# Attention values moved directly behind the scores, with transposes, projection, VectorE's batch work and the row scatters re-ordered

### Which function is being tuned?

```python
xn = _layernorm(x, axis=-1)
x = x + attn(xn, wqkv, wo, q_norm_w, k_norm_w) + ffn(xn, gate_w, expert_w)

def attn(x, ...):                       # B, T, C = 16, 512, 256; H, D = 16, 64
    q, k, v = (to_heads(t) for t in jnp.split(jnp.einsum('btc,oc->bto', x, wqkv), 3, axis=-1))
    q, k = _rope(_rmsnorm(q, q_norm_w), cos, sin), _rope(_rmsnorm(k, k_norm_w), cos, sin)
    s = jnp.einsum('bhtd,bhsd->bhts', q, k) * D ** (-0.5)
    p = softmax(jnp.where(causal, s, -jnp.inf))
    out = jnp.einsum('bhts,bhsd->bhtd', p, v).transpose(0, 2, 1, 3).reshape(B, T, H * D)
    return jnp.einsum('bte,ce->btc', out, wo)

def ffn(x, gate_w, expert_w):
    chosen = jnp.argmax(jnp.einsum('bsh,eh->bse', x, gate_w), axis=-1)
    return x + (the product of each row with expert_w[chosen])
```

### What was edited?

On PE the values product of u - 1 comes straight after the scores of u; before, an expert tile, the transposes `pt3` and `xs` and the first q/k/v tile stood between the two. `pt3` and, outside the last units, `xs` move to the end of the unit, in front of the next scores; the expert tile moves behind `pt0`, the transposes of k and q are split around `pt1.1`, and `qkv3` moves behind `pt2`. In the unit that transposes a new batch, projection and expert stand ahead of the q/k/v tiles. ACT and DVE follow that order: ACT runs softmax 0 and 1 back to back and also scales `prob` 3 within the unit, and DVE empties `o` right after it has scaled the first probabilities. DVE's batch work leaves the place between the row maxima and that scaling for the unit's end. Ranks are found one unit later, for the last group slots one unit earlier, and rows are scattered in two lots of four (of the last group in units that are two apart), not 3, 3 and 2. No computation is added or left out. `uses`, which repeats PE's order for the banks, and the split of `transpose_qk` into two calls are cut from the diff.

```diff
@@ -246,12 +246,15 @@
 
         def ranks_in(u):
 
-            return batch_of(u) // GROUP if live(u) and u % (GROUP * PAIRS) == PAIRS - 1 else None
+            if u == U - PAIRS - 1:
+                return G - 1
+            return batch_of(u) // GROUP if live(u) and u % (GROUP * PAIRS) == PAIRS and u < U - PAIRS else None
+
+        def first_in(u):
+            return ranks_in(u)
 
         def slots_in(u):
-            if u >= U - PAIRS:
-                return ranks_in(u - 1)
-            return ranks_in(u - 2)
+            return G - 1 if u == U - PAIRS - 1 else ranks_in(u - 1) if u < U - PAIRS - 1 else None
 
         @lru_cache(None)
         def sorted_tiles(u):
...
@@ -359,7 +374,7 @@
             return g_bank(u - 1, ("kt", "qt")[n])
 
         def pt_bank(u, k, part):
-            return g_bank(u + 1 if k == 3 else u, f"pt{k}.{part}")
+            return g_bank(u, f"pt{k}.{part}")
 
         def score_ps(u, k):
 
@@ -377,14 +392,13 @@
 
         def scatters(u):
 
-            for n in range(3):
-                g = slots_in(u - 1 - n)
+            for n in range(2):
+                g = slots_in(u - 2 - n)
                 if g is not None and g < G - 1:
-                    return g, range(3 * n, min(3 * n + 3, GT))
-            for n in range(3):
-                g = slots_in(u - n)
+                    return g, range(4 * n, 4 * n + 4)
+                g = slots_in(u - 1 - 2 * n)
                 if g == G - 1:
-                    return g, range(3 * n, min(3 * n + 3, GT))
+                    return g, range(4 * n, 4 * n + 4)
             return None
 
         def gathers(u):
...
@@ -636,15 +650,14 @@
                 if live(u):
 
                     pool.wait_ge(s_scaled_prob[1], u + 1)
-                if live(u) and pair_of(u) == STATS_PAIR and batch_of(u) + 1 < B:
+                if live(u) and pair_of(u) == NORM_PAIR and batch_of(u) + 1 < B:
                     row_deviations(batch_of(u) + 1)
                 if 0 <= u < E:
                     split_weights(u)
                 if live(u) and pair_of(u) in (0, START_PAIR):
                     start_rows(batch_of(u), pair_of(u))
-                found = ranks_in(u - 3) if u >= U - PAIRS else ranks_in(u - 2)
-                if found is not None:
-                    find_tiles(found)
+                if ranks_in(u - 2) is not None:
+                    find_tiles(ranks_in(u - 2))
                 if live(u + 2):
                     if live(u + 1):
...
@@ -753,65 +766,72 @@
             def unit(u):
                 now = tiles_now(u)
                 if live(u - 1):
-                    take_pt(u - 1, 2, 1)
-                    scale_probs(u - 1, 3)
+                    take_pt(u - 1, 3, 0)
+                if not tiles_now(u - 1):
+                    for i in sorted_tiles(u - 1):
+                        take_xs(u - 1, i)
                 if 0 <= u < 4:
                     high_weights(6 + u)
                 if 0 <= u < E:
                     split_weights(u)
                 if live(u):
                     softmax(u, 0)
-                for i in tiles_before(u):
-                    take_ys(u, i)
-                if live(u - 1):
-                    take_pt(u - 1, 3, 0)
-                if turns_x(u):
-                    for i in sorted_tiles(u):
-                        take_xs(u, i)
-                    take_xt(batch_of(u) + 1)
-                if live(u):
                     softmax(u, 1)
-                for i in sorted_tiles(u)[0:2] if not turns_x(u) else ():
-                    take_xs(u, i)
-                if live(u):
-                    softmax(u, 3)
-                if live(u + 2) and not turns_x(u):
-                    take_qkv(u + 2, 0)
                 if live(u - 1):
                     take_o(u - 1)
+                for i in now[0:2]:
+                    take_xs(u, i)
                 if turns_x(u):
+                    take_xt(batch_of(u) + 1)
+                if live(u):
+                    scale_probs(u, 0)
+                if turns_x(u):
+                    softmax(u, 3)
+                    softmax(u, 2)
+                    for i in tiles_before(u):
+                        take_ys(u, i)
+                if live(u + 2):
                     take_qkv(u + 2, 0)
+                    take_qkv(u + 2, 1)
+                if live(u) and not turns_x(u):
+                    softmax(u, 3)
+                if live(u):
+                    if u == 0:
+                        act.wait_ge(s_w_free, 4)
+                    take_pt(u, 1, 0)
+                if live(u) and not turns_x(u):
+                    softmax(u, 2)
+                if now:
+                    for i in tiles_before(u):
+                        take_ys(u, i)
                 for i in now[0:1]:
                     take_ys(u, i)
                 for i in now[2:3]:
                     take_xs(u, i)
                 if live(u):
-                    scale_probs(u, 0)
-                if live(u + 2):
-                    take_qkv(u + 2, 1)
-                if live(u):
-                    if u == 0:
-                        act.wait_ge(s_w_free, 4)
-                    take_pt(u, 1, 0)
-                    softmax(u, 2)
-                for i in now[1:3]:
-                    take_ys(u, i)
-                if live(u):
                     take_pt(u, 0, 0)
+                if not turns_x(u) and not now:
+                    for i in tiles_before(u):
+                        take_ys(u, i)
                 if live(u + 1):
                     take_qk(u + 1, 0)
                 if live(u):
                     take_pt(u, 1, 1)
                 if live(u + 1):
                     take_qk(u + 1, 1)
+                for i in now[1:3]:
+                    take_ys(u, i)
                 if u == -1:
                     high_weights(4)
                     high_weights(5)
                 if live(u + 2):
                     take_qkv(u + 2, 2)
+                if live(u):
+                    scale_probs(u, 3)
+                    take_pt(u, 2, 0)
+                    take_pt(u, 2, 1)
+                if live(u + 2):
                     take_qkv(u + 2, 3)
-                if live(u):
-                    take_pt(u, 2, 0)
 
             def high_weights(n):
                 dst, src, raw = tuple(weight_chunks())[n]
...
@@ -982,45 +1001,56 @@
                 now = tiles_now(u)
                 if live(u):
                     scores(u)
-                for i in tiles_before(u):
-                    expert(u, i)
-                if live(u - 1):
-                    transpose_probs(u - 1, 3, 0)
-                for i in sorted_tiles(u)[0:2]:
-                    transpose_xs(u, i)
-                if turns_x(u):
-                    transpose_xn(batch_of(u) + 1)
-                elif live(u + 2):
-                    qkv(u + 2, 0)
                 if live(u - 1):
                     values(u - 1)
                 if turns_x(u):
+                    transpose_xn(batch_of(u) + 1)
+                    project(u)
+                    for i in tiles_before(u):
+                        expert(u, i)
+                for i in now[0:2]:
+                    transpose_xs(u, i)
+                if live(u + 2):
                     qkv(u + 2, 0)
+                    qkv(u + 2, 1)
+                if live(u):
+                    transpose_probs(u, 1, 0)
+                if projection(u) and not turns_x(u):
+                    project(u)
+                if ranks_in(u) is not None:
+                    ranks(u)
+                if now:
+                    for i in tiles_before(u):
+                        expert(u, i)
                 for i in now[0:1]:
                     expert(u, i)
                 for i in now[2:3]:
                     transpose_xs(u, i)
-                if live(u + 2):
-                    qkv(u + 2, 1)
-                if live(u):
-                    transpose_probs(u, 1, 0)
-                if projection(u):
-                    project(u)
-                if ranks_in(u) is not None:
-                    ranks(u)
+                if live(u):
+                    transpose_probs(u, 0, 0)
+                if not turns_x(u) and not now:
+                    for i in tiles_before(u):
+                        expert(u, i)
+                if live(u + 1):
+                    transpose_qk(u + 1, 0)
+                if live(u):
+                    transpose_probs(u, 1, 1)
+                if live(u + 1):
+                    transpose_qk(u + 1, 1)
                 for i in now[1:3]:
                     expert(u, i)
-                if live(u):
-                    transpose_probs(u, 0, 0)
-                    transpose_probs(u, 1, 1)
-                if live(u + 1):
-                    transpose_qk(u + 1)
                 if live(u + 2):
                     qkv(u + 2, 2)
-                    qkv(u + 2, 3)
                 if live(u):
                     transpose_probs(u, 2, 0)
                     transpose_probs(u, 2, 1)
```

(131 more changed lines are left out.)

10 lines of the change are left out of this document (4 added, 6 removed).

### Where does the old version spend its time?

One profiled execution on the slowest core, in us unless ns is written; L12 is line 12 of the kernel. 1 busy time (PEld: TensorE's weight loads), 2 busy tenths in 40 slices (PEclk: granted clock), 3 DMA queues, 4 the chain that ended last, 5 costly groups with the idle time before them and its releaser, 6 DMA issues.

```text
span 1960.3 us, 51315 instructions
## 1 busy us (share of the span) xinstructions
PE 1919.6 (98%) x17288; PEld 1676.3 (86%) x17288; DVE 1709.1 (87%) x3916; ACT 1609.3 (82%) x5099; POOL 1393.5 (71%) x2063
## 2 busy tenths in 40 slices
PE   6999999999999999999999999999999999999996
PEld 5788888888888888888888888888888888888885
DVE  6988888888898888888888888989989888898875
ACT  5988888888888888888888888888888888888875
POOL 8878676587756867668775687767877668765854
PEclk9999999999999999999999999999999999999999
DMA  6110211112311132111321112211222212221245
GB/s 211 60 55 20 72 60 55 60 47 80 97 61 50 47 95 93 50 50 53 101 87 61 58 62 81 83 50 64 74 72 77 65 56 66 71 93 50 81 152 159
DMA packets 85138, 145.99 MB, mean 74 GB/s; under 512 B 9872, under 2 KB 63504, under 8 KB 84752
## 3 DMA queue, kind: packets, MB, share of 16 engines
q1 hardware_dynamic: 78736, 125.93, 19.8%
q0 software_dynamic: 6144, 16.79, 2.7%
HBM read 102.05 MB, written 40.63 MB: 73 GB/s over the span
## 4 chain that ended last, share of the span: by engine, by line
PE 94%; DVE 3%; issue 1%; POOL 1%; ACT 1%; DMA 0%; DVEq 0%; POOLq 0%; ACTq 0%
PE ps_g L844 43%; PE ps_g L966 14%; PE ps_g L977 14%; PE ps_s L925 10%; PE ps_g L906 6%; PE ps_g L925 2%; PE ps_s L920 2%; PE ps_g L871 1%; PE ps_g L920 1%; DVE neg_max L1159 1%; PE ps_g L853 1%; DVE prob L1171 0%; ACT prob L709 0%; POOL xn L592 0%; DMA xn<-y_dram,slot_i 0%
## 5 line engine op out<-in xcount | busy, mean ns | idle before, releaser
L562 POOL TENSOR_TENSOR qk_rot<-qk_cos,qk_sin 128x128 f32<-128x128 f32 x1024 | 443.1, 464 | 455.6 <-PE ps_g L906 402.5
L844 PE MATMUL ps_g<-w_qkv,xn_t 128*128 128x384 f32 (+1 forms) x3072 | 634.7, 350 | 2.4 <-DVE xn_t L1071 1.5
L844 PEld LDWEIGHTS ps_g<-w_qkv,xn_t 128*128 128x128 f32 x3072 | 522.3, 189 | 26.1 <-issue 22.6
L568 POOL TENSOR_TENSOR rms_inv<-ss,neg_half 128x8 f32<-128x8 f32 x256 | 425.9, 1664 | 0.0
L709 ACT ACTIVATE prob<-ps_s,neg_max 128x512 f32<-128x512 f32 (+2 forms) x768 | 418.6, 570 | 0.1
L717 ACT ACTIVATE prob_t<-ps_g 128x512 f32<-128x512 f32 (+2 forms) x768 | 394.0, 535 | 9.2 <-PE ps_g L966 7.7
L966 PE MATMUL ps_g<-ident,prob 128*128 128x128 f32 x2560 | 365.6, 273 | 6.5 <-DVE prob L1171 3.4
L573 POOL TENSOR_TENSOR qk_rot<-qk_rot,rms_inv 128x256 f32<-128x256 f32 x512 | 317.8, 642 | 20.0
L966 PEld LDWEIGHTS ps_g<-ident,prob 128*128 128x128 f32 x2560 | 299.9, 141 | 21.4 <-DVE prob L1171 5.9
L1159 DVE TENSOR_REDUCE neg_max<-ps_s 128x2 f32<-128x1024 f32 (+2 forms) x384 | 308.3, 859 | 0.0
L977 PE MATMUL ps_g<-prob_t,v 128*64 128x512 f32 (+3 forms) x2048 | 303.9, 439 | 4.2 <-ACT prob_t L717 3.5
(11 more groups left out here) (122 smaller groups left out, 3045.3 us busy)
## 6 DMA issues: line engine op xcount, KB each, us to landing
w_tile<-w_dram SPq DMA_DIRECT2D x120, 512.0 KB, 3.4
x_rows_s<-x_dram SPq DMA_DIRECT2D x120, 128.0 KB, 2.1
y_dram<-y_rows_s SPq DMA_DIRECT2D x120, 128.0 KB, 1.7
xin<-in_x SPq DMA_DIRECT2D x16, 512.0 KB, 4.0
out<-acc SPq DMA_DIRECT2D x15, 512.0 KB, 2.9
w_dram<-w_tile SPq DMA_DIRECT2D x8, 512.0 KB, 3.0
x_dram<-xn SPq DMA_DIRECT2D x2, 1920.0 KB, 17.6
y_back<-in_expert_t SPq DMA_DIRECT2D x8, 256.0 KB, 4.0
```

What stands on the lines that cost most here:

```text
L562: r = pool.tensor_tensor(rot[:, :, a, :], cos[:, :, a, :], sin[:, :, 1 - a, :], ALU.add)
L568: pool.tensor_tensor(rms_inv[:, ts[0]:ts[-1] + 1, :], ss[:, ts[0]:ts[-1] + 1, :], neg_half[:, :, :], ALU.pow).then_inc(s_pool_self, 1)
L844: r = pe.matmul(ps, lhs(a, c), rhs(b, c), start=(c == parts[0] and (a, b) == TERMS[0]), stop=(c == parts[-1] and (a, b) == TERMS[-1]))
```

### How fast was the old version?

| | |
|---|---|
| median of three runs | 1962.29 us (1962.26 to 1962.68) |
| profiled execution | 1962.05 us, its span 1960.3 us |
| PE busy | 1919.6 us (98%) |
| DVE busy | 1709.1 us (87%) |
| ACT busy | 1609.3 us (82%) |
| GpSimd (POOL) busy | 1393.5 us (71%) |
| granted TensorE clock | 0.997 of full speed |
| chain that ended last | PE 94%, DVE 3%, issue 1%, POOL 1%, ACT 1% |

### Faster or slower?

New time over old: 1.0132, so slower.

The changed kernel takes 1988.57 us (median of 4 runs, 1988.14 to 1988.83), the kernel before beside it 1962.49 us: a ratio of 1.0132, 95% interval 1.0114 to 1.0149, or 26 us slower. The profiled execution has a span of 1987.0 us and a granted clock of 0.995.

What follows compares the result with a forecast made beforehand. The prediction took TensorE to bound the kernel in the middle, with almost no visible waits to remove. It summed 1962 - 5 (middle) - 2.5 (tail) to about 1955 us, range 1938 to 1966.

Steps and rivals of the forecast that it cites:

- TensorE bounds, nearly no waits to remove: Middle of the kernel: TensorE busy 239.96 of 240 us, so only the order of matmul kinds inside busy time can gain.
- Leaving the scores costs the next group 0.2 us, which may be saved: Middle: matmuls right behind the 64-row scores pay about 0.2 us extra; if values pay nothing there, 22 us saved.
- the 5 us taken off for the middle: Middle: about 110 units could save 0.2 us each, 22 us; a quarter taken as likely, about 5 us.
- The second 0.2 us: Middle: the q/k/v tile behind the values product takes 1.25 us against 1.05 behind transposes; still paid after the change.
- The tail gives 2 to 3 us: Last units: earlier pt3 transposes and projection ahead of more expert work shorten TensorE's waits, 2 to 3 us off.
- The way to the other side: Middle: pt1 transposes and projection's bank come due sooner; VectorE 0.1 us late every unit gives about 1975 us; slower: 0.16.

### Why was the prediction wrong?

Forecast were 1955 us and a faster kernel; measured were 1988.57 us against 1962.49, 26 us slower.

**The main cause.** The new order takes away the time that TensorE's own work gave VectorE, and it hands the bank of the values output `o` to a user that comes sooner. Between the scores and the pt1 transposes (of probabilities that VectorE has to scale first) stood an expert tile, the pt3 and xs transposes, two q/k/v tiles and the values product; now only values and q/k/v stand there. Read from the traces, in plain units, those of 14.8 us in both kernels, pt1 starts 8.31 us after the unit's first mask matmul before and 6.99 after, while VectorE has finished the scaling at about 7.0 and 6.7: some 1.3 us of room became 0.3. The next user of `o`'s bank was 0.89 us behind VectorE's emptying of it; now it is the projection, 0.15 us behind. A plain unit still fits (14.78 and 14.77 us), with nothing to spare. VectorE's batch work (statistics, normalising, choosing experts, slots, adding expert rows), up to 2.6 us in one unit, and its work on a new x do not fit: behind the unit that chooses experts and adds their rows a unit takes 15.56 us instead of 14.79, the units that transpose a new x 16.86 and 16.41 instead of 15.74. In three further kinds of unit behind batch work pt1 is on time (7.00 to 7.04 us) and the projection is late, at 7.69 to 7.72 us instead of 7.43, waiting for `o`'s bank; in the unit of 15.56 us values, pt1 and projection are all late. Over units 16 to 111 the lengths grow by 16.6 us in all, over the first 16 by 4.9 and over units 112 to 126 by 5.9.

Runs show that it is the order and not the place of the batch work alone. With VectorE's batch work at its old place in the new order the kernel took 2038.16 us, with the turning unit put back as well 2028.99 us; with the batch work at the unit's end in the old order 2000.95 us. So:

```
us                      batch work between row maxima and scaling   batch work at the unit's end
order of before         1962                                        2001
changed order           2038                                        1989
```

Of the 2038, some 18 us come from one unit of 16 in which finding first tiles and slots then meet; 2020 would still be the worse place. Each order has its own better place, and the changed one loses 26 us even at its better one. When the expert tile was put back in front of pt1 (in the kernel with the turning unit put back, 1983.55 us), units behind batch work were no longer than plain ones, all 15.18 us, and their projections started at 8.05 to 8.18 us, never over 0.13 us behind a plain unit's. The tile was then missing in front of the k and q transposes, where every unit lost 0.43 us, and the kernel took 2014.12 us. No run gave the room back without taking it elsewhere.

**"TensorE bounds, nearly no waits to remove" was right** for plain units: same matmuls, same 14.8 us, though that they were full said nothing of how near the other engines stood.

**"Leaving the scores costs the next group 0.2 us, which may be saved" was wrong**, and with it the 5 us taken off for the middle. The expert tile's 0.91 us behind the scores against 0.71 elsewhere was read from the chain, which lays modelled ends end to end. From start to start the expert tile takes 0.82 us there and 0.80 behind transposes in the changed kernel, the scores 2.45 and 2.46 whatever follows them, values 2.30 both times. The second 0.2 us, of a q/k/v tile behind values (1.25 us against 1.05), turns round: from start to start that tile takes 1.15 us and the one behind transposes 1.22. The 0.2 us was where the model put an end, not time that an order can save. The Trainium skill's TensorEngine Tiling (Array Packing), Key Properties, states that changing the tiling mode drains TensorE; no run here puts a price on that.

**"The tail gives 2 to 3 us" was wrong.** The waits of 0.73 us for transposed probabilities and 0.95 us for the expert's columns, one of each in the unit before the last, did go, but two of the last units wait 0.89 us each for VectorE's scaling instead, and units 119 and 120, where the last group's ranks, first tiles and slots now meet, take 16.09 and 18.29 us instead of 15.09 and 15.92.

**The step that failed: VectorE's lateness was put at nothing in the sum.** The sum was 1962 less 5 in the middle less 2.5 in the tail, without a term for VectorE. The way to the other side was named: pt1 and the projection's bank come due within about 1 us of VectorE's scaling and its emptying of `o`, priced at 1975 us if every unit were 0.1 us late; a slower kernel was given a chance of 0.16. That is the mechanism, under-weighted and mis-sized: it struck not all units a little but six kinds of sixteen by 0.3 to 1.1 us, 16.6 us in the middle alone. VectorE's margin was weighed by its mean busy time (213.84 of 240 us) and not in the units with batch work, though the change moved that work. The bank of the fourth rope product of a unit, VectorE's last read of a q/k/v tile, which lies next to that work and which values now need 2.5 us after the first mask, was not seen at all; it cost 0.43 us in one kind of unit.

What stays open: how the 26 us divide between the values product directly behind the scores, the moved expert tile, the moved pt3 and xs transposes and the new order of banks. No run took the values product back to its old place, and none changed a bank alone. Only the turning unit was priced by itself: with its work put back the kernel took 1983.55 us, 5 us less. The 4.9 us of the first 16 units were read from the traces and not tried, and the scatters in lots of four were not tried either.

### What carries over to other kernels?

Before work of a saturated engine is moved, write down for each hand-off how long before its use the other engine is done, in the worst unit and not the usual one, and count the banks as hand-offs: where banks are handed round in a fixed order, moving a tile gives every use between its old and its new place another bank. A tile between a producer and its consumer is slack; taking it out can make a stall and does not shorten the engine's own work. Compare kinds of matmul from start to start, never by chained ends.

### What did the runs show that was not expected?

- The place of VectorE's batch work alone is worth 39 us in the old order (1962 to 2001 us), and in the new one 50 us the other way (2038 to 1989 us), some 18 of them from two steps that then fall into one unit.
- TensorE's busy time rose from 1919.6 to 1932.8 us for the same 17288 matmuls: about half of a 26 us loss was booked as busy.
- A bank was taken over 0.05 to 0.15 us after VectorE's read of it ended (751.86 to 752.00, 757.19 to 757.34 and 784.44 to 784.59, and 785.42 to 785.47). The Trainium skill's PSUM — Partial Sum Buffer, section "PSUM bank collisions raise a hardware error", gives the rule to guard PSUM with semaphores by bank and quadrant, not by address; the kernel's waits keep to it, and these are the gaps that the hand-offs left here when TensorE was waiting.
